# Quantising the squared-ReLU layer's first matrix first, and running its layer beside the last quantisation jobs, in an eight-core audio-tower kernel

## The chip, the cores and the metric

The kernel runs on the 8 cores of one Trainium2 chip. Each core has TensorE (PE), VectorE (DVE), ScalarE (ACT), GpSimd (POOL) and SyncE (SP), and 16 DMA engines. The metric is the device time of one execution on the slowest core, in microseconds. Every core does the same work on its own eighth of the batch; no core waits for another.

## The reference

The input has 64 sequences; each is cut into 10 overlapping patches of 128 values and embedded in 512 dimensions, so a core holds 8 sequences, T = 80 rows. Four layers follow, each an attention and a feed-forward part with a layer norm in front:

- L0: softmax attention with 32 heads, then a second attention (16 heads) with a mixture of 8 experts of width 352;
- L1: low-rank attention, then `relu(x @ fc.T)**2 @ proj.T` with fc and proj of 2048 x 512, both **int5-quantised inside the kernel**: for every block of 64 weights 16 shrink factors are tried, and the one with the least squared error is kept;
- L2: attention with 32 heads, then a SiLU feed-forward whose gate, up and down matrices are **ternary-quantised inside the kernel** (mean of the magnitudes of 64 weights as scale, then -1, 0 or 1), with an RMS norm before the down product;
- L3: attention, then a SiLU feed-forward with given ternary weights.

The part that the change touches:

```python
amax = jnp.max(jnp.abs(wb), axis=-1, keepdims=True)
for s in SHRINKS:                       # 16 candidates
    scale = base * s
    deq = clip(round(wb / scale), -15, 15) * scale
    err = sum((deq - wb) ** 2)          # keep the scale of the least err
h = h + squared_relu(layernorm(h), w_fc_q, w_proj_q)
```

## The kernel before

**Two threads.** The program is written as two lists of steps, `steps` (the main thread: all layers in order) and `quant` (the quantisation). Each step gives every engine its part, and `late_act`, `late_dve` parts stand in entries of their own (`Late`). Per engine a list of run lengths, `ORDER["pe"]`, `["act"]` and `["dve"]`, says how many entries of the one thread are issued before the other has its turn. This order is fixed in the program; an engine that waits at an entry holds all behind it. GpSimd runs `quant` first, then `steps`.

**Quantisation.** Work comes in jobs of 128 x 2048 weights (1 MB). Jobs 0 to 7 are int5: four of L1_pr (the projection), then four of L1_fc. Per job and candidate `Place` rounds on ScalarE (L1507; two candidates of jobs 4 to 7 on VectorE, L1516), `Differ` forms the error on TensorE in two halves of PSUM (L1545, L1552), `Squared` squares it on ScalarE (L1570), and `Sum` adds blocks of 64 on VectorE (L1589). Then `Choose` and `Dequant` (L1604 to L1637) run on VectorE, and `TurnHalf` transposes the job on TensorE (L1658) and copies it back on ScalarE (L1663). All jobs but the last are then stored to DRAM from ScalarE's queue (L1667) and loaded again as slabs; job 7 is kept in SBUF. The turn of job j stands one job's length behind its search.

Jobs 8 to 19 are ternary: L2_dn 0 to 3, then L2_gu in pairs 0, 4, 1, 5, ... `Narrow` writes the magnitudes and a bfloat16 copy on ScalarE (L1748, L1750) and then issues the load of the job two further into the float32 buffer that it has freed. `Magnitude` masks the signs on VectorE (L1763), `FoldMagnitude` adds magnitudes on TensorE (L1787) and VectorE (L1796 to L1801), `Half` is two times two instructions on VectorE (L1821, L1822; L1824, L1825), and `TurnWeights` transposes quarters on TensorE (L1704, L1705) and ScalarE (L1710). Four sets of buffers turn in a ring; jobs 8 to 15 are stored (L1713), 16 to 19 kept. A set counts as free when its job's store has landed.

**The squared-ReLU layer.** `mlp("relu2", ...)` runs four chunks of 512 hidden values. `Up` (L1133) multiplies by an fc job, `late_act` takes the ReLU (L1147), `late_dve` squares (L1176), `HidTurn` transposes on TensorE (L1214) and copies (L1224), `Down` (L1264) adds all 512 outputs of a chunk with a slab of the stored projection, and the last sum goes into h on VectorE (L1294). Chunk c's Up needs fc job c, here jobs 4 to 7. `hidT` has two buffers. The normalisation's scale is applied at the end (`LateScale`).

**The slab queue.** SyncE issues all weight slabs in program order into 5 places of 8 KB per partition (`RING`); each waits for the reader of its place and, for stored matrices, for the stores.

**Positions in the order, counted along the lists.** On TensorE the first score product of L1's attention stands behind candidate 9 of job 7, the L1 output projection behind candidate 15 of job 7, and the first `Up` of the squared-ReLU layer behind that job's last candidate. On VectorE the first score mask of L2's attention stands behind the second half of job 12.

## Time and profile before

| | us |
|---|---|
| runs shown | 814.00, 815.06, 826.17; median 815.06 |
| profiled execution | 813.27 |
| span of its slowest core | 811.5 (cores 807.7 to 811.5) |
| PE busy | 665.4 (82%) |
| DVE busy | 681.5 (84%) |
| ACT busy | 607.5 (75%) |
| POOL busy | 18.7 (2%) |

Busy time is the sum of an engine's instructions within the span; PE's matmuls overlap, so that a record of 0.59 us follows the one before by 0.43. A chain of waits follows from the last instruction back to what released each one. Releasers are inferred. Rows name an instruction by its line in the kernel.

### The profile page before, as it was taken

What the parts mean: (1) busy time and instruction counts of PE and PEld (TensorE: products, weight loads), DVE (VectorE), ACT (ScalarE), POOL (GpSimd) and SP (SyncE); (2) the same over time, 40 slices, a digit from 0 to 9 for tenths busy, and PEclk for the clock granted to TensorE, in tenths of its full rate; (3) what the DMA queues carried; (4) which work ended last, traced back from release to release, by engine and by line L of the source; (5) the groups of instructions that cost most, each with busy time, mean ns of one, the idle gap of its engine ahead of it and who ended that gap; (6) DMA issues with size and microseconds to landing.
All of it is one profiled execution on the core that took longest, in us unless ns stands there. A gap on an engine that the chain in (4) does not pass through costs nothing.

```text
span 811.5 us, 9191 instructions; the slowest of 8 cores (807.7 to 811.5 us)
## 1 busy us (share of the span) xinstructions
PE 665.4 (82%) x3283; PEld 317.6 (39%) x3283; DVE 681.5 (84%) x924; ACT 607.5 (75%) x632; POOL 18.7 (2%) x37
## 2 busy tenths in 40 slices
PE   4997997985775689899999989666997587977688
PEld 1333442421231334344444434223456555644343
DVE  4699999999999999899979989989768978965242
ACT  4999889898989989998998998894675466510110
POOL 4400000000000000000000000000000000000000
PEclk9999999998999999999999999997999698997699
DMA  7942032450140024146446425105879255588120
GB/s 209 309 160 97 1 133 75 146 165 0 61 140 1 0 54 139 55 150 209 149 147 211 132 96 214 48 0 189 281 201 278 98 181 192 169 274 261 40 78 9
DMA packets 41469, 108.58 MB, mean 134 GB/s; under 512 B 12064, under 2 KB 21072, under 8 KB 35792
## 3 DMA queue, kind: packets, MB, share of 16 engines
q1 hardware_dynamic: 16560, 77.58, 29.2%
q10 hardware_dynamic: 24864, 30.41, 12.0%
q8 instruction: 27, 0.44, 0.2%
q14 instruction: 18, 0.15, 0.1%
HBM read 96.28 MB, written 11.70 MB: 133 GB/s over the span
## 4 chain that ended last, share of the span: by engine, by line
PE 40%; DVE 37%; ACT 13%; issue 8%; DMA 1%; ACTq 0%; DVEq 0%
DVE errs L1589 15%; ACT w_err L1570 7%; PE bank L1133 7%; PE half L1545 6%; PE half L1552 6%; PE bank L1264 5%; PE bank L596 4%; ACT w_int L1507 3%; PE half L1133 2%; DVE compact L816 2%; PE bank L991 2%; DVE masked L812 1%; PE half L1542 1%; DVE w_int L1632 1%; PE half L1704 1%
## 5 line engine op out<-in xcount | busy, mean ns | idle before, releaser
L1589 DVE TENSOR_REDUCE errs<-w_err 128x32 f32<-128x2048 f32 x128 | 287.4, 2278 | 22.5 <-ACT w_err L1570 21.9
L1570 ACT ACTIVATE w_err<-half 128x1024 f32<-128x1024 f32 x256 | 252.8, 1057 | 32.4 <-PE half L1552 21.5
L1507 ACT ACTIVATE w_int<-w_ratio 128x2048 uint8<-128x2048 f32 x120 | 233.9, 1950 | 3.3 <-DVE w_ratio L1465 3.3
L1545 PE MATMUL half<-w_int,w_err 128*128 128x512 fp8e4 x480 | 147.8, 390 | 53.7 <-ACT w_err L1570 53.4
L1552 PE MATMUL half<-w_int,w_err 128*128 128x512 fp8e4 x512 | 157.1, 389 | 3.3 <-DVE w_int L1516 3.3
L1545 PEld LDWEIGHTS half<-w_int,w_err 128*128 128x128 bf16 x480 | 36.1, 99 | 150.2 <-ACT w_err L1570 123.2
L1552 PEld LDWEIGHTS half<-w_int,w_err 128*128 128x128 bf16 x512 | 50.7, 99 | 73.0 <-issue 14.3
L1133 PE MATMUL bank<-slab,xT 128*80 128x352 f32 (+1 forms) x176 | 62.5, 490 | 1.6 <-ACT xT L554 1.0
L596 PE MATMUL bank<-slab,xT 128*80 128x512 f32 (+4 forms) x128 | 51.3, 530 | 4.6 <-DVE rows L660 3.8
L991 PE MATMUL bank<-slab,oT 128*80 128x512 f32 x88 | 44.1, 628 | 2.7 <-ACT oT L926 2.7
L1264 PE MATMUL bank<-slab,hidT 128*80 128x512 f32 (+1 forms) x86 | 40.6, 593 | 0.0
L1542 PE MATMUL half<-w_ratio,c_ident 128*128 128x512 f32 x64 | 34.8, 670 | 4.3 <-ACT w_nat L1663 3.1
L1133 PEld LDWEIGHTS bank<-slab,xT 128*80 128x80 f32 x176 | 26.2, 154 | 26.1 <-issue 7.3
L596 PEld LDWEIGHTS bank<-slab,xT 128*80 128x80 f32 x128 | 19.2, 160 | 23.8 <-issue 17.6
L1704 PE MATMUL half<-ident,w_err 128*128 128x128 bf16 x144 | 22.0, 232 | 6.4 <-ACT w_err L1710 3.0
L1710 ACT CAST w_err<-half 128x512 bf16<-128x512 f32 x24 | 14.0, 585 | 14.7 <-PE half L1705 13.7
L991 PEld LDWEIGHTS bank<-slab,oT 128*80 128x80 f32 x88 | 13.1, 158 | 22.0 <-issue 14.7
L1704 PEld LDWEIGHTS half<-ident,w_err 128*128 128x128 bf16 x144 | 14.9, 105 | 15.9 <-issue 13.4
L1542 PEld LDWEIGHTS half<-w_ratio,c_ident 128*128 128x128 f32 x64 | 12.3, 210 | 19.9 <-issue 9.1
L919 PE MATMUL bank<-fullT,vbuf 80*64 80x80 f32 (+2 forms) x224 | 19.4, 265 | 0.6 <-ACT oT L926 0.6
L1465 DVE TENSOR_TENSOR w_ratio<-w_ratio,gstat 128x2048 f32<-128x2048 f32 x8 | 18.3, 2286 | 0.7 <-ACT w_ratio L1453 0.7
L554 ACT COPY xT<-bank 128x320 f32<-128x320 f32 x9 | 3.9, 430 | 20.1 <-PE bank L545 20.1
(276 smaller groups left out, 951.7 us busy)
## 6 DMA issues: line engine op xcount, KB each, us to landing
w_nat<-in_n_L_gu ACTq DMA_DIRECT2D x8, 1024.0 KB, 6.6
slab<-in_moe_d SPq DMA_DIRECT2D x8, 768.0 KB, 4.5
slab<-in_moe_g SPq DMA_DIRECT2D x8, 704.0 KB, 4.0
slab<-in_moe_u SPq DMA_DIRECT2D x8, 704.0 KB, 4.0
slab<-in_L0a_wq SPq DMA_DIRECT2D x4, 1024.0 KB, 15.1
slab<-in_L0a_wo SPq DMA_DIRECT2D x4, 1024.0 KB, 5.4
slab<-in_L0f_wq SPq DMA_DIRECT2D x4, 1024.0 KB, 4.7
slab<-in_L0f_wo SPq DMA_DIRECT2D x4, 1024.0 KB, 5.6
```

The costliest lines, as they stand in the source:

```text
L596: i = e.matmul(self.bank[0:T, c:c + n], src[0:kn, k, :], w[0:kn, k, :], start=(k == 0), stop=(k == len(kw) - 1))
L919: i = e.matmul(mix_bank.ap[p:p + dp, c * T:(c + 1) * T], vbuf[:, v * dp:(v + 1) * dp], self.turn.g[:, j, :], start=True, stop=True)
L991: i = e.matmul(self.bank[0:T, :], oT[:, self.at + c, :], self.slab.by_depth(D)[:, c, :], start=(self.at + c == 0), stop=(self.last and c = ...
L1133: i = e.matmul(o, x[:, k, :], rhs, start=(k == 0 and x is xs[0]), stop=(k == KC - 1 and x is xs[-1]))
L1264: i = e.matmul(acc_bank.ap[0:T, :], x[0:n, j, :], w[0:n, j, :], start=(self.first and j == 0 and x is xs[0]), stop=(self.last and j == len ...
L1507: e.activation(c.r, c.job.v, ACT.Relu, bias=QMAX, scale=-1.0 / c.n).then_inc(q_placed.sem, 1)
L1542: e.matmul(bank, ident[:, :], c.job.v[:, part], start=True, stop=False)
L1545: e.matmul(bank, take, c.before.r[:, part].bitcast(F8), start=False, stop=True, skip_group_check=True)
L1552: i = e.matmul(bank, add, c.r[:, part].bitcast(F8), start=False, stop=True, skip_group_check=c.k > 0)
L1570: e.activation(c.d[:, half * HALF:(half + 1) * HALF], halves[half][:, :], ACT.Square, bias=-c.lacks * c.n).then_inc(q_sq.sem, 1)
L1589: e.tensor_reduce(c.job.errs[:, c.k, :], by_group(c.d), AX, ALU.add).then_inc(q_read.sem, 1)
L1704: e.matmul(self.bank.ap[:, c:c + P], w[:, c:c + P], ident16[:, :], start=True, stop=False)
```

## The change

It renames jobs 0 to 3 to L1_fc and 4 to 7 to L1_pr. The squared-ReLU layer gets a function of its own: four `Up`s, `HidTurn`s with four `hidT` buffers (two of them in the 128-partition tile `full0`), then four turns of a quarter of job 6 (`TurnEarly`, through PSUM bank 2, in the main thread) in place of its `TurnHalf`s, four `Down`s of 384 columns with what jobs 4 to 6 stored, and `LastOutputs`: 16 products of the last 128 columns with job 7, kept in SBUF, and the sum into h.

Ternary jobs 10 to 19 are loaded straight to bfloat16 into their set by `NarrowLoad`, a DMA that converts, on GpSimd's queue; `Narrow` has then only the magnitudes on ScalarE, and `Magnitude` waits for the load, and for the store that last used its sign buffer. A set counts as free once its job is transposed. The load of job j + 4 is issued behind job j's last turns. The zero padding of L2's values (L744 to L748, one fill) moves from GpSimd to VectorE.

The order lists are new from their early part on. Counted along them as above: on TensorE the first score product of L1's attention stands behind candidate 6 of job 6, the projection behind candidate 12 of job 6, the first `Up` behind candidate 1 of job 7, the last quarter of job 6 behind candidate 11, the `Down`s behind candidate 15, and three of four parts of `LastOutputs` behind the fold of job 8, the last part behind that of job 9. On VectorE the layer's sum into h stands behind the second half of job 8, and the first score mask of L2's attention behind the second half of job 12.

```diff
+EARLY = INT5_JOBS - 2
+
+NATURAL = INT5_JOBS + 2
...
-        full = [sb(f"full{i}", [T, 8, T]) for i in range(2)]
+        wide = [sb(f"full{i}", [P, 8, T]) for i in range(2)]
+        full = [w[0:T, :, :] for w in wide]
...
-        hidT = [sb(f"hidT{i}", [P, KC, T]) for i in range(2)]
+        hidT = [sb(f"hidT{i}", [P, KC, T]) for i in range(2)] + [wide[0][:, i * KC:(i + 1) * KC, :] for i in range(2)]
...
-            def pool(self, e):
+            def late_dve(self, e):
                 if self.pad:
...
+                self.closes = width < D and turn.up.c == 3
...
-                w, ws = self.slab.by_depth(D), widths(self.up.n)
+                w, ws = self.slab.by_depth(self.width), widths(self.up.n)
...
-                        i = e.matmul(acc_bank.ap[0:T, :], x[0:n, j, :], w[0:n, j, :],
+                        i = e.matmul(acc_bank.ap[0:T, 0:self.width], x[0:n, j, :], w[0:n, j, :],
                                      start=(self.first and j == 0 and x is xs[0]),
-                                     stop=(self.last and j == len(ws) - 1 and x is xs[-1]))
+                                     stop=((self.last or self.closes) and j == len(ws) - 1 and x is xs[-1]))
...
+        class LastOutputs(Step):
+
+
+            def __init__(self, turns, job):
+                self.turns, self.job, self.late = turns, job, turns[0].up.late
+                self.weights = job.slab = Kept(job.w, job.turned)
+                self.at = job.j * P
+                self.done = self.weights.read = added.mark()
+                for t in turns:
+                    t.to.free = self.done
+                self.summed = acc_bank.free = summed.mark()
+
+            def pe(self, e):
+                for t in self.turns:
+                    e.wait_ge(*t.copied)
+                e.wait_ge(*self.weights.arrived)
+                for c, t in enumerate(self.turns):
+                    if c:
+                        yield
+                    for k in range(KC):
+                        at = (c * KC + k) * P
+                        i = e.matmul(acc_bank.ap[0:T, self.at:self.at + P], t.to.ap[:, k, :], self.weights.ap[:, at:at + P],
+                                     start=(c == 0 and k == 0), stop=(c == KC - 1 and k == KC - 1))
+                i.then_inc(added.sem, 1)
+
+            def late_dve(self, e):
+
+                e.wait_ge(*self.late.done)
+                e.wait_ge(*self.done)
+                e.scalar_tensor_tensor(out=h[:, :], in0=acc_bank.ap[0:T, :], scalar=self.late.square, in1=h[:, :],
+                                       op0=ALU.mult, op1=ALU.add).then_inc(summed.sem, 1)
+                e.wait_ge(*self.summed)
+
+        def squared_relu(norm):
+
+
+            up, turn, width, job = {}, {}, 3 * P, jobs[INT5_JOBS - 1]
+            stored_pr = [j.stored for j in jobs[INT5_JOBS - 4:INT5_JOBS - 1]]
+            for c in range(5):
+                if c < 4:
+                    up[c] = Up("relu2", c, MLP_CHUNK, [quantised_slab("L1_fc", c)], norm)
+                    steps.append(up[c])
+                if c >= 1:
+                    turn[c - 1] = HidTurn(up[c - 1])
+                    steps.append(turn[c - 1])
+                if c < 4:
+                    steps.append(Late(up[c]))
+                if c >= 1:
+                    steps.append(Late(turn[c - 1]))
+            for part in range(4):
+                emit(TurnEarly(jobs[EARLY], part))
+            for c in range(4):
+                part = stores["L1_pr"][:, c * SLAB:(c + 1) * SLAB].rearrange("p (k n) -> p k n", n=D)[:, :, 0:width]
+                dn = Down(turn[c], Slab(part, stored_pr), False, width=width)
+                steps.append(dn)
+            return emit(LastOutputs([turn[c] for c in range(4)], job)).summed
...
-                at = n % 3 if n < INT5_JOBS + 2 else (INT5_JOBS + n % 2) % 3
-                self.buf = nat_bufs[at]
-                self.w, self.load_free = self.buf.ap, self.buf.free
-                assert n < len(nat_bufs) or self.load_free
-                self.in_sem, self.half_in = nat_in[at].sem, None
-                self.arrived = nat_in[at].mark(16)
+                at, self.half_in = n % 3, None
+                if n < NATURAL:
+                    self.buf = nat_bufs[at]
+                    self.w, self.load_free = self.buf.ap, self.buf.free
+                    assert n < len(nat_bufs) or self.load_free
+                    arriving = nat_in[at]
+                else:
+                    arriving = set_in[n % 4]
+                self.in_sem, self.arrived = arriving.sem, arriving.mark(16)
...
+            def take_set(self):
+                self.set = sets.next()
+                self.sign_free = self.set.sign_free
+                self.set_free = [self.set.free] if self.set.free else [b.free for b in self.set.holders if b.free]
...
+        class NarrowLoad(Step):
+
+
+            def __init__(self, job):
+                self.job = job
+                job.take_set()
+
+            def pool(self, e):
+                job = self.job
+                for f in job.set_free:
+                    e.wait_ge(*f)
+                w = job.set.w
+                e.dma_start(w.rearrange("p (c i) -> p c i", i=D) if job.up else w, job.load).then_inc(job.in_sem, 16)
+
+        class TurnEarly(Step):
+
+
+            def __init__(self, job, part):
+                self.job, self.part = job, part
+                self.cols = slice(part * JOBW // 4, (part + 1) * JOBW // 4)
+                self.bank_free, self.turned, self.copied = turn_bank.free, early_turned.mark(), early_copied.mark()
+                turn_bank.free = self.copied
+
+            def pe(self, e):
+                e.wait_ge(*self.job.done)
+                if self.bank_free:
+                    e.wait_ge(*self.bank_free)
+                w = self.job.w[:, self.cols]
+                for c in range(0, JOBW // 4, P):
+                    t = e.transpose(turn_bank.ap[:, c:c + P], w[:, c:c + P], ident[:, :])
+                t.then_inc(early_turned.sem, 1)
+
+            def late_act(self, e):
+                e.wait_ge(*self.turned)
+                e.copy(self.job.w[:, self.cols], turn_bank.ap[:, :]).then_inc(early_copied.sem, 1)
+                if self.part == 3:
+                    e.wait_ge(*self.copied)
+                    e.dma_start(self.job.store, self.job.store_view(self.job.w)).then_inc(self.job.stored[0], 16)
...
-                    self.stored = job.stored = job.set.free = stored[job.matrix][job.number % 4].mark(16)
+                    self.stored = job.stored = job.set.sign_free = stored[job.matrix][job.number % 4].mark(16)
+                    job.set.free = self.turned
...
         class Narrow(Step):
-            next_job = None
-
             def __init__(self, job):
-                job.set = sets.next()
                 self.job = job
-                self.free = [job.set.free] if job.set.free else [b.free for b in job.set.holders if b.free]
-                job.narrow = job.buf.free = t_narrow.mark()
+                if job.number < NATURAL:
+                    job.take_set()
+                job.narrow = t_narrow.mark()
+                if job.number < NATURAL:
+                    job.buf.free = job.narrow
 
             def act(self, e):
-                e.wait_ge(*self.job.arrived)
-                for f in self.free:
-                    e.wait_ge(*f)
-                e.activation(self.job.set.mag, self.job.w, ACT.Abs)
-                yield
-                e.copy(self.job.set.w, self.job.w).then_inc(t_narrow.sem, 1)
-
-                if self.next_job:
-                    self.next_job.start_load(e)
+                job = self.job
+                e.wait_ge(*job.arrived)
+                if job.number < NATURAL:
+                    for f in job.set_free:
+                        e.wait_ge(*f)
+                    e.activation(job.set.mag, job.w, ACT.Abs)
+                    yield
+                    e.copy(job.set.w, job.w).then_inc(t_narrow.sem, 1)
+                else:
+                    e.activation(job.set.mag, job.set.w, ACT.Abs).then_inc(t_narrow.sem, 1)
...
-                e.wait_ge(*self.job.narrow)
+                e.wait_ge(*(self.job.narrow if self.job.number < NATURAL else self.job.arrived))
+                if self.job.sign_free:
+                    e.wait_ge(*self.job.sign_free)
...
-                e.wait_ge(*self.job.split)
+                e.wait_ge(*self.job.narrow)
...
-            todo = [(m, j) for m in ("L1_pr", "L1_fc") for j in range(4)]
+            todo = [(m, j) for m in ("L1_fc", "L1_pr") for j in range(4)]
...
-                if at % 16 == 0 and 2 <= at // 16 <= len(todo):
+                if at % 16 == 0 and 2 <= at // 16 < len(todo):
                     turns = [TurnHalf(made[at // 16 - 2], half) for half in range(2)]
+                elif at == 16 * len(todo):
+                    made[EARLY].turned_by_main()
+                    load.append((s + 2, coming[EARLY + 3]))
...
-                        narrow = Narrow(jobs[INT5_JOBS + j])
-                        quant.append(narrow)
-                        if j + 2 < len(todo):
-                            narrow.next_job = Job(*todo[j + 2])
+                        quant.append(Narrow(jobs[INT5_JOBS + j]))
+                    elif at == 1 and j < 2:
+                        quant.append(Magnitude(jobs[INT5_JOBS + j]))
+                        if j == 1:
+                            for k in (2, 3):
+                                quant.append(NarrowLoad(Job(*todo[k])))
...
+                        if at == 7 and j + 4 < len(todo):
+                            quant.append(NarrowLoad(Job(*todo[j + 4])))
...
-        pr_done = complete("L1_pr")
-        written = mlp("relu2", 4, MLP_CHUNK, lambda c: [quantised_slab("L1_fc", c)],
-                      lambda c: Slab(stores["L1_pr"][:, c * SLAB:(c + 1) * SLAB], pr_done), n)
+        written = squared_relu(n)
```

## Rows read from the trace of the kernel before

**Rows 1.** Stretches: length; busy us of PE, PEld, DVE, ACT, POOL; clock; DMA share, GB/s.

```profile
0.00:567.00 567.00, 465.73 (x1972) 200.03 (x1973) 520.02 (x586) 509.96 (x493) 18.47 (x36) 0.97 0.36 117
500.00:567.00 67.00, 46.42 (x241) 21.33 (x240) 62.40 (x61) 53.12 (x55) 0.00 (x0) 0.91 0.26 98
567.00:611.00 44.00, 42.08 (x248) 20.38 (x246) 29.10 (x51) 29.73 (x31) 0.00 (x0) 0.99 0.79 243
611.00:628.00 17.00, 13.56 (x140) 11.69 (x141) 15.87 (x42) 8.84 (x13) 0.20 (x1) 0.90 0.93 284
628.00:707.00 79.00, 61.72 (x579) 43.57 (x575) 69.66 (x126) 46.09 (x62) 0.00 (x0) 0.85 0.51 162
707.00:812.00 105.00, 82.30 (x350) 41.96 (x349) 46.88 (x122) 12.83 (x33) 0.00 (x0) 0.85 0.41 132
```

**Rows 2.** Chain of waits, 552 to 630 us: start, length, work.

```profile
569.29 0.70 DVE h L998
...
575.57 4.31 PE bank L1133 x10
...
610.25 0.76 DVE h L1294
...
628.62 0.88 DVE masked L812 x2
```

**Rows 3.** In order of time, 553 to 576 us: start, length, engine, line, operation.

```profile
551.41 4.47 DVE L1589 TENSOR_REDUCE errs<-w_err 128x32 f32<-128x2048 f32 x2
...
564.60 2.29 DVE L1637 TENSOR_TENSOR w_nat<-w_int,gstat 128x2048 f32<-128x2048 int16 x1
...
567.01 1.91 ACT L1748 ACTIVATE w_int<-w_nat 128x2048 bf16<-128x2048 f32 x1 [3.96 <-DVE w_nat L1637]
...
568.83 1.88 ACT L1750 CAST w_int<-w_nat 128x2048 bf16<-128x2048 f32 x1
...
569.09 1.91 PE L1658 MATMUL half<-c_ident,w_nat 128*128 128x128 f32 x16
...
572.42 1.94 ACT L1663 COPY w_nat<-half 128x1024 f32<-128x1024 f32 x2
...
573.65 0.20 DVE L529 TENSOR_SCALAR norm_scales<-norm_scales 80x1 f32<-80x1 f32 x1
...
574.51 1.07 PE L1787 MATMUL half<-w_int,ident 128*128 128x128 bf16 x16
```

**Rows 4.** By line, 567 to 708 us: count, busy us, mean ns, idle before.

```profile
L1710 ACT CAST w_err<-half 128x512 bf16<-128x512 f32 x24 | 14.0, 585 | 14.7 <-PE half L1705 13.7 <-ACT w_int L1750 0.9
...
L1821 DVE TENSOR_TENSOR w_err<-w_err,gstat 128x2048 bf16<-128x2048 bf16 x6 | 7.3, 1222 | 0.1
...
L1763 DVE TENSOR_SCALAR w_err<-w_err 128x2048 uint16<-128x2048 uint16 x6 | 4.1, 688 | 3.3 <-ACT w_err L1750 3.2
...
L1176 DVE TENSOR_TENSOR row_out<-row_tmp 80x512 f32<-80x512 f32 x4 | 2.7, 684 | 1.6 <-ACT row_tmp L1147 1.6
...
L1147 ACT ACTIVATE row_tmp<-bank 80x512 f32<-80x512 f32 x4 | 2.4, 592 | 6.1 <-PE bank L1133 5.7 <-ACT w_err L1750 0.5
```

**Rows 5.** ScalarE in order of time, 567 to 728 us.

```profile
595.14 0.54 ACTq L1713 DMA_DIRECT2D L_dn_store<-w_int  x1
...
605.85 1.92 ACT L1748 ACTIVATE w_int<-w_nat 128x2048 bf16<-128x2048 f32 x1
```

**Rows 6.** DMA issues, 545 to 628 us: count, KB each, us to landing.

```profile
slab<-L_pr_store SPq DMA_DIRECT2D x4, 1024.0 KB, 6.4
...
w_nat<-in_n_L_gu ACTq DMA_DIRECT2D x4, 1024.0 KB, 7.2
...
L_fc_store<-w_nat ACTq DMA_DIRECT2D x1, 1024.0 KB, 4.1
```

**Rows 7.** The page's DMA issues, whole span.

```profile
slab<-in_L0a_wq SPq DMA_DIRECT2D x4, 1024.0 KB, 15.1
```

More of the change, by code:

```diff
@@ L299, in build @@
         e_bufs, hid_bufs = tmp_bufs, out_bufs
-        g_bufs, u_bufs, hidT_bufs = (Ring([Buffer(b) for b in bufs]) for bufs in (hid_g, hid_u, hidT))
+        g_bufs, u_bufs, hidT_bufs = (Ring([Buffer(b[:, :, :] if bufs is hidT else b) for b in bufs]) for bufs in (hid_g, hid_u, hidT))
         slab_list, other_loads = [], []
@@ L2049, in build @@
         l3_loaded = Vectors(pairs=[(s, ins[n_]) for s, n_ in zip(l3_scales, ("l3_gate_s", "l3_up_s"))],
-                            after=[job.narrow for job in jobs[-2:]] + [jobs[INT5_JOBS - 1].slab.read])
+                            after=[job.narrow for job in jobs[INT5_JOBS:NATURAL]] + [jobs[INT5_JOBS - 1].slab.read])
         n = Norm(h[:, :], D, xT, written, "ln_rms", vec, 1e-24 / D, late=3)
```

26 lines of the change are left out of this document (15 added, 11 removed), and 33 rows, old and new, of the table ORDER.

## The prediction

> **What bounds the kernel now.** I read the busy table by stretch first, then the chain of waits between the stages it points to, then the instructions in order of time where the chain changes engine.
>
> The table cuts the span at the change's seams [rows 1]. Up to 567 us VectorE is busy 520.0 us and ScalarE 510.0 us: the int5 search saturates both, while TensorE works 465.7 us. In the search's last 67 us VectorE is still at 62.4, but ScalarE leaves 13.9 us idle and TensorE 20.6 us. Then comes the stretch the change is about, 567 to 611 us: VectorE 29.1 of 44, TensorE 42.1 of 44. From 611 to 707 VectorE is again at 85.5 of 96. The last 105 us hold only main-thread work.
>
> The chain says why [rows 2]. L1's attention adds into h at 569.3, almost when the search's last dequantisation ends (564.60 + 2.29 = 566.9 us) [rows 3]. After that the squared-ReLU layer runs alone, one float32 matmul record behind another at 4.31/10 = 0.431 us, and its h comes at 610.25. So 44.1 us lie between the last dequantisation and the end (611.0) of the layer. The first L2 score mask follows at 628.6: 61.7 us after the dequantisation.
>
> **The change, part by part.** The sum has four terms.
>
> *The search's end (T).* All that L1's attention and the new position of the ups move is moved by one job, about 67 us; that alone only re-sorts work. New ahead of T is: on VectorE four squarings, 2.7 us [rows 4], and the h-sum and norm of 569.29 to about 573.85, 4.6 us by the clock, some 4 busy [rows 2, 3]: together 6.7. On ScalarE four ReLUs, 2.4 us [rows 4]; four hidT copies and one xT copy, each at most a quarter copy's 0.58, so up to 2.9; and four quarter copies of 0.58 us for two half copies of 0.97 (1.94/2), 0.4 [rows 3, 4]: together up to +5.7. Each quarter turn waits on TensorE for the copy before it in the one bank, and the next candidate's differences stand behind it; they are spread over three candidates, one copy each. On TensorE 16 products with 512 outputs, each two records: 32 x 0.431 = 13.8 us, and three quarters of as much again for the narrow Downs, 10.3. TensorE's part has the 20.6 us of room of the last job, and its last 10.3 stand in the order behind the last candidate, where VectorE chooses and dequantises for 11 us (last sum 555.9, dequantisation 566.9 [rows 3]) and TensorE has nothing of the search. If that cover fails they cost up to 10.3. VectorE's 6.7 has no such cover, at 62.4 of 67. Bounds: 0 (it fits into idle time of the search, 47.0 us on VectorE) and 13.8 + 10.3 = 24 (TensorE work adds fully). I take 5, near the VectorE row: T moves from 566.9 to 571.9. The first load is now an fc tile of 2 KB pieces; it has the same bytes, and I cost it at nothing, bounds -1 and +2.
>
> *From T to the new h.* Narrow of job 8 needs T and takes 3.8 us on ScalarE [rows 3]; then mask, fold (1.07 on TensorE), half 0, mask of job 9 (whose narrowing ends at T + 9.6: 3.8 + two half copies 1.9 + 3.8) and half 1 stand ahead of the last sum on VectorE. A half is two instructions of 1.22 us, a mask 0.69 [rows 4]; from T + 9.6 one mask and one half remain, so that queue ends near T + 12.7. Behind the sum stand the norm and all later halves: a late last product would hold the ternary work too. TensorE has the 16 last products by then: each 128 of 512 columns, 2 x 0.431/4 = 0.22 us, 3.4 in all; bounds 1.9 (sixteen 128-column transposes took 1.91 [rows 3]) and 6.9 (a record's 0.431 each). They wait for the half copies at T + 5.8, and the last of them behind job 9's fold at T + 10.7, so they are hidden at either bound but the upper. h is ready at T + 13.5, against 44.1 before: 31 us less.
>
> *From h to the L2 scores.* Here most of the 31 is given back. The order on VectorE still has five jobs' halves (8 to 12) ahead of the first score mask, in both kernels. VectorE did 29.1 + 15.9 = 45.0 us between 567 and 628 [rows 1]; without the squarings, the L1 sum and norm it has 38 left. With 5.8 us of waits in the queue above (3.9 for the narrowing, 1.1 for the fold, 0.8 for job 9) 1.1 like those of 611 to 628 (17 less 15.9), and 0.7 for the fill of L2's padding that GpSimd did (no VectorE row; at most a mask's 0.69), scores come at T + 46. The lower bound is 38 + 5.8 = 44; the upper 38 / (29.1/44), the busy share of 567 to 611, = 57. I stay near the lower, as L2's heads and the halves are all ready work by then. So scores at 617.9 instead of 628.6: -10.7.
>
> *From there to 707.* VectorE works 69.7 of 79 us; ScalarE loses the cast to bfloat16, 1.89 us [rows 3], of ten jobs, six of them here. At most VectorE's idle 9.3 can go. I take 3.5, for the pieces in which the mask waited for the narrowing; bounds 0 and 9.3. The last 105 us keep their work: 0.
>
> *The queues.* GpSimd has no instruction in the windows from 500 on but one [rows 1]; behind a waiting load there stands only the next load. Job 8's last turned quarter was stored at 595.14 and job 12's narrowing began at 605.85 [rows 5]: 10.7 us, in which a load into the freed set must land. Loads of this size took 7.2 us at the median here, and 15.1 in the crowded start [rows 6, 7]. I cost it at nothing, bounds 0 and the third rival below. The new wait of a mask for the store of the job four before (4.1 us for twice the bytes) is covered by the same 10.7. On SyncE's queue the narrow slabs wait for job 6's store, the L2 weights behind them. The last quarter copy stands four candidates of 67/16 = 4.2 us and 13 us of last sum and dequantisation ahead of T, so 30 us; store 4.1 and four slabs of at most 6.4 one by one are 29.7, the first ready at T - 19, and the Downs start at T - 11: hidden, at worst a few us late.
>
> Here the Trainium skill speaks against the change: "SBUF — State Buffer", section "SBUF: two separate sides", says a DMA from GpSimd's queue has its descriptors written by GpSimd, which a two-port VectorE instruction locks out meanwhile. This trace has no such load; by the rule each would start later by a mask of 0.69 us at most, once per job, and the sum would stay.
>
> **The sum.** -10.7 - 3.5 = -14.2 (the 5 us at T are in the first term). The profiled execution took 813.3 us, span 811.5, so 799.1. The median of the runs shown, 815.06, is 1.8 above the profiled one; as a median I predict 801 us, 1.7% less. About 2% is what a measurement of this kernel can tell from no change; that edge is 799.
>
> **Rivals.**
> *The gain is kept almost whole.* VectorE then sets the end alone: from T to 707 its work is 45.0 + 69.7 - 7 = 107.7 us, and with 5.8 of waits that ends at 571.9 + 113.5 = 685.4 instead of 707: -21.6, or 793 us; 788 with T unmoved. For it: ScalarE is relieved, TensorE has 24 us less after T. Against it: the highest share of VectorE in any stretch here is 62.4 of 67. Chance 0.25.
> *The search swallows it.* TensorE or ScalarE binds in the last job once attention and ups stand inside it, T moves by 12 to 24 and the result is 808 to 820. For it: candidates already cost 53.1 us of ScalarE in 67, and sit close to their pace. Against: the room named. This also holds the case that the ups move but the end does not. Chance 0.22.
> *The loads on GpSimd's queue become the bound, slower.* A set is held about 28 us per job (567.01 to 595.14) plus its load L, and four sets turn: (L + 28)/4 per job. VectorE's own pace would be about 10 us, so it decides from L = 12; eight loads reuse a set, each us over 12 costs 8/4 = 2 us. At L = 15 it is 807, at L = 30, four times the median, 801 + 36 = 837: slower by 2.7%. It needs L over 27 for a loss of 2%. For it: a conversion in the transfer, which this trace shows nowhere. Against: a share of 0.51 of the DMA engines from 628 on [rows 1]. Chance 0.12, half of it beyond 831.
>
> **How the numbers follow.** My own case has 0.41, range 796 to 806. A chance of 0.80 is held from 790 to 816. Faster by over 2% (under 799): the first rival's 0.25 and a third of my case, 0.39. Slower by over 2% (831): 0.06. Within: 0.55.
>
> **What would show it.** In the changed trace: the last dequantisation ends at 567 to 577; the ups stand in the last job; h is summed 12 to 16 us behind it; the score mask comes 44 to 52 behind it, with VectorE over 85% busy; masks and narrowings of jobs 12 to 19 wait for no DMA. It is wrong if the ups' stretch shows TensorE full with ScalarE waiting for it (second rival), or ternary work waiting for w_nat's successors' loads (third).

## The result, and the profile after

The changed kernel takes **822.3 us** (821.3 to 823.6, three runs) against 815.1: a ratio of 1.0076, 95% interval 1.0051 to 1.010. I had predicted 801 and a range up to 816; it is slower, by less than 2%. Times below are medians over all runs of a kernel, and its ratio leaves out those runs in which the cores of one die showed a lower granted clock and took some per cent longer; where a median and a ratio differ, the ratio decides.

The busy table of its profiled execution (core 5; us, then the busy time of TensorE, its weight load, VectorE, ScalarE, GpSimd, the granted clock, the share of the DMA engines, GB/s), cut at jobs 2 to 7 of the search, each from one job's last dequantisation to the next, and then at the stages behind T:

```profile
core 5 of [0, 1, 2, 3, 4, 5, 6, 7], span 819.3 us
173.80:261.20 87.40, 65.73 (x274) 30.56 (x273) 83.12 (x135) 70.61 (x71) 0.00 (x0) 0.90 0.23 80
261.20:324.70 63.50, 56.03 (x231) 26.41 (x231) 59.31 (x66) 60.40 (x57) 0.00 (x0) 0.97 0.36 120
324.70:388.30 63.60, 61.69 (x238) 26.02 (x237) 56.38 (x41) 60.57 (x60) 0.00 (x0) 1.00 0.48 160
388.30:458.10 69.80, 65.28 (x263) 29.15 (x261) 65.18 (x78) 65.73 (x68) 0.00 (x0) 1.00 0.53 158
458.10:524.80 66.70, 50.41 (x255) 21.65 (x255) 65.15 (x77) 60.37 (x61) 0.00 (x0) 0.97 0.22 74
524.80:584.60 59.80, 44.72 (x175) 18.03 (x174) 47.72 (x30) 46.94 (x48) 1.27 (x2) 0.95 0.36 94
...
584.60:607.20 22.60, 15.48 (x102) 10.18 (x100) 7.41 (x10) 9.22 (x6) 0.00 (x0) 0.82 0.49 149
607.20:638.20 31.00, 22.61 (x214) 19.41 (x214) 28.82 (x61) 16.00 (x22) 2.25 (x3) 0.78 0.63 114
638.20:736.40 98.20, 83.17 (x708) 56.60 (x708) 84.79 (x158) 40.80 (x67) 3.70 (x5) 0.86 0.67 163
736.40:819.30 82.90, 63.40 (x246) 30.79 (x246) 33.94 (x91) 8.98 (x26) 0.00 (x0) 0.85 0.34 119
```

The same view of the kernel before (core 0):

```profile
core 0 of [0, 1, 2, 3, 4, 5, 6, 7], span 811.5 us
172.90:245.20 72.30, 49.28 (x185) 18.21 (x184) 69.10 (x94) 66.70 (x60) 0.00 (x0) 0.93 0.22 71
245.20:310.90 65.70, 46.71 (x221) 21.22 (x219) 63.58 (x72) 61.63 (x59) 0.00 (x0) 0.97 0.15 43
310.90:375.90 65.00, 60.28 (x250) 28.12 (x249) 61.34 (x68) 60.63 (x62) 0.00 (x0) 0.97 0.39 122
375.90:438.70 62.80, 60.55 (x235) 25.76 (x234) 56.24 (x42) 59.98 (x58) 0.00 (x0) 1.00 0.49 161
438.70:508.60 69.90, 65.38 (x266) 29.29 (x264) 65.28 (x79) 66.40 (x69) 0.00 (x0) 1.00 0.49 162
508.60:566.90 58.30, 37.72 (x205) 17.56 (x204) 53.97 (x54) 44.52 (x47) 0.00 (x0) 0.89 0.18 66
...
628.60:726.60 98.00, 78.12 (x676) 53.05 (x676) 81.98 (x156) 49.96 (x69) 0.00 (x0) 0.88 0.56 179
```

Read the first column of each row and VectorE's busy time. Job 2 lasts 87.4 us, with VectorE at 83.1, where it lasted 72.3: L0f's attention has come in beside L0a's tail. Jobs 3 and 4, which lost main-thread work, last 63.5 and 63.6 with VectorE at 59.3 and 56.4. T, the last dequantisation's end, comes at 581 to 586 us over the cores, 583.4 in the mean, not at the 571.9 of the prediction.

The last four rows of the changed kernel are the stages behind T: T to the new h, h to the first L2 score mask, mask to the h of L2's last layer, and the rest. The last row of the kernel before is its stretch from mask to that h.

In the first of them VectorE works 7.4 of 22.6 us; for the rest it waits. Over the cores this stage takes 14.4 to 22.6 us; 13.5 was predicted. What it waits for stands in the chain of waits of the changed kernel (start, duration, what; SPq is SyncE's queue), which answers to [rows 2]:

```profile
558.84 6.15 DMA L_pr_store<-w_nat
565.08 0.37 SPq L2230
...
566.70 24.02 DMA slab<-L_pr_store
590.85 5.35 PE bank L1275 x8
596.20 0.89 PE half L1734 x8
597.12 1.94 ACT w_nat L1739 x2
599.19 1.07 PE half L1907 x16
```

Job 6's store is issued 25.7 us ahead of T and lands 19.6 ahead of it, where the prediction had 30 and some 26. The four narrow slabs are issued behind it within 2 us and run beside each other; the last lands at 590.7, 6 us behind T, and job 7's turning halves (L1734) stand behind the last Down on TensorE. SyncE's queue had waited 46.3 us for that store, and each slab took in the median twice the 6.4 us of [rows 6] (DMA issues of core 5, 555 to 600 us: count, KB each, median us to landing; L2's wk and wv stood behind them and took 23.2 and 18.0):

```profile
slab<-L_pr_store SPq DMA_DIRECT2D x4, 768.0 KB, 12.9
L_pr_store<-w_nat ACTq DMA_DIRECT2D x1, 1024.0 KB, 6.1
```

Over the cores the last slab lands between 4.6 us ahead of T and 6.2 behind it. Where it lands 0.8 or more ahead, T to h is 14.4 and 14.8 us; where it lands 6.2 behind, 22.6.

### The profile page after: what moved, and what is told of

Same layout as the page of the kernel before. It is cut to its first block, busy times and chain, and to the rows that moved or that the text cites. A ratio compares the mean times of both kernels' runs of the same rounds, so it can differ in the third digit from the quotient of the medians.

```text
span 819.3 us, 9249 instructions; the slowest of 8 cores (806.5 to 819.3 us)
## 1 busy us (share of the span) xinstructions
PE 668.8 (82%) x3315; PEld 326.8 (40%) x3315; DVE 682.2 (83%) x925; ACT 589.5 (72%) x624; POOL 25.8 (3%) x46
## 4 chain that ended last, share of the span: by engine, by line
DVE 38%; PE 36%; ACT 13%; issue 7%; DMA 5%; SPq 0%; ACTq 0%; DVEq 0%
DVE errs L1665 13%; PE bank L1143 7%; ACT w_err L1646 6%; PE half L1621 5%; PE half L1628 5%; PE bank L1275 5%; PE bank L606 3%; DMA slab<-L_pr_store 3%; ACT w_int L1583 2%; PE bank L1001 2%; DVE compact L826 2%; PE half L1143 2%; DVE masked L822 1%; PE half L1618 1%; DMA w_nat<-in_n_L_fc 1%
## 5 line engine op out<-in xcount | busy, mean ns | idle before, releaser
L1143 PE MATMUL bank<-slab,xT 128*80 128x352 f32 (+1 forms) x184 | 65.9, 493 | 0.5 <-ACT xT L564 0.5
L1001 PE MATMUL bank<-slab,oT 128*80 128x512 f32 x88 | 41.9, 596 | 2.1 <-ACT oT L936 2.1
L1143 PEld LDWEIGHTS bank<-slab,xT 128*80 128x80 f32 x184 | 27.9, 153 | 26.8 <-issue 7.0
L1618 PE MATMUL half<-w_ratio,c_ident 128*128 128x512 f32 x64 | 32.9, 638 | 4.0 <-ACT w_nat L1739 2.6
L1820 PE MATMUL half<-ident,w_err 128*128 128x128 bf16 x144 | 23.1, 240 | 11.7 <-ACT w_err L1826 5.7
L1275 PE MATMUL bank<-slab,full 128*80 128x512 f32 (+2 forms) x46 | 23.8, 660 | 8.3 <-DMA slab<-L_pr_store 8.3
L606 PEld LDWEIGHTS bank<-slab,xT 128*80 128x80 f32 x128 | 19.2, 162 | 25.2 <-issue 19.9
L1826 ACT CAST w_err<-half 128x512 bf16<-128x512 f32 x24 | 14.0, 585 | 18.8 <-PE half L1821 18.6
L1739 ACT COPY w_nat<-half 128x1024 f32<-128x1024 f32 x14 | 14.2, 1021 | 9.9 <-PE half L1734 9.8
L1501 DVE TENSOR_REDUCE gstat<-w_nat 128x32 f32<-128x2048 f32 (+1 forms) x8 | 17.2, 2145 | 3.4 <-DMA w_nat<-in_n_L_fc 3.4
L1001 PEld LDWEIGHTS bank<-slab,oT 128*80 128x80 f32 x88 | 12.5, 151 | 18.2 <-issue 11.7
L1618 PEld LDWEIGHTS half<-w_ratio,c_ident 128*128 128x128 f32 x64 | 11.7, 197 | 18.6 <-issue 8.7
## 6 DMA issues: line engine op xcount, KB each, us to landing
slab<-in_L0a_wq SPq DMA_DIRECT2D x4, 1024.0 KB, 17.4
```

Source lines behind the costliest of these rows:

```text
L606: i = e.matmul(self.bank[0:T, c:c + n], src[0:kn, k, :], w[0:kn, k, :], start=(k == 0), stop=(k == len(kw) - 1))
L1001: i = e.matmul(self.bank[0:T, :], oT[:, self.at + c, :], self.slab.by_depth(D)[:, c, :], start=(self.at + c == 0), stop=(self.last and c = ...
L1143: i = e.matmul(o, x[:, k, :], rhs, start=(k == 0 and x is xs[0]), stop=(k == KC - 1 and x is xs[-1]))
L1275: i = e.matmul(acc_bank.ap[0:T, 0:self.width], x[0:n, j, :], w[0:n, j, :], start=(self.first and j == 0 and x is xs[0]), stop=((self.last ...
L1618: e.matmul(bank, ident[:, :], c.job.v[:, part], start=True, stop=False)
L1820: e.matmul(self.bank.ap[:, c:c + P], w[:, c:c + P], ident16[:, :], start=True, stop=False)
```

## Experiments

Two theories for T. A, placement: main-thread work that enters a full job is paid for, and work that leaves a job is not credited below some floor. B: the ups and quarter copies, that is, new work, made T late. For T to h: the wait for job 6's store, or the shape of the slabs' pieces. T and the job times below are read from each kernel's trace; the ratios are to the kernel before on the same chip. In the diffs, words between braces stand for the order lists, which are long, and `...` for code left out.

**The main thread pulled forward, alone.**

```diff
 kernel before
-ORDER = { the kernel before's lists }
+ORDER = { main thread up to L1's attention: the changed kernel's positions; behind it: as before }
```

> The kernel before, with one thing changed: the main thread's slices up to L1's attention stand where the changed kernel has them, one job earlier from job 2 on; the squared-ReLU layer still follows the search as before, the loads are as before. Theory A (placement): L0f's attention and L0a's tail meet in job 2 (VectorE main work 34.5 us there instead of 20.2), and ScalarE's 63.5 us a job lets jobs 3 to 7 win back little. Job 2 takes 85 to 88 us instead of 71.4, and the last dequantisation, 566.9 before, comes at 576 to 582, less than the changed kernel's 583 because no ups stand in job 7; the end is 8 to 14 us later, 823 to 829. Theory B (the added ups, quarter copies and fc-first layout made T late, the shift only re-sorts): T at 567 to 571, the end within 4 us of 815.

828.8 us, ratio 1.017 (1.0146 to 1.0195). Jobs 2 to 7 last 87.4, 63.9, 63.6, 69.9, 67.5 and 53.9 us on core 5, whose rows for jobs 2 and 7 are:

```profile
172.70:260.10 87.40, 65.77 (x274) 30.45 (x273) 83.08 (x136) 70.55 (x71) 0.00 (x0) 0.90 0.24 74
...
525.00:578.90 53.90, 25.75 (x114) 9.13 (x112) 45.20 (x27) 43.14 (x38) 0.00 (x0) 0.93 0.15 49
```

T comes at 576.5 to 580.3, 578.6 in the mean, against 566.6 in the kernel before. Theory A holds: 12 us of lateness come with the shift alone, and this costs more than the whole change does. The changed kernel's job 7 lasts 59.8 instead of 53.9: 5.9 us for all the new work in it, where I had put 5. (By the means of T it is 583.4 less 578.6, 4.8 us.)

**L0f alone pulled, and L0f with MoE.**

```diff
 kernel before
+ORDER: L0f one job earlier, all behind it as before        (pull_l0f)
+ORDER: L0f and MoE one job earlier, L1 as before           (pull_moe)
```

> The kernel before, with only the slices of L0f (its attention and projection) where the changed kernel has them, one job earlier; MoE, L1 and all behind stay where they were. Theory A (a job lasts as long as VectorE's work in it, but no less than some 63 to 64 us, so work that leaves a full job is paid where it arrives and not credited below that floor): job 2 takes 87 us instead of 71.4, job 3 falls from 65.9 to 63.5 and no other changes, so T goes from 567 to 579 to 581 and the end to 827 to 830, as in the run in which everything was pulled. Theory E (the loss came with MoE and L1 being pulled, whose products and low-rank norms share jobs with more of the search): T within 5 us of 567.

> The kernel before, with L0f and MoE one job earlier and L1 left where it was, so that a gap of main-thread work of about a job lies between them. Theory A: job 2 87, jobs 3 and 4 63.5 each, job 5 (only MoE's last products in it) 63 to 64, job 6 66 to 70, job 7 58: T at 573 to 579. If the floor were not there (VectorE's work alone, 51 to 56 us of search in a job), the jobs with little main work would take 56 to 60 us and T would come back to 567 to 570.

832.5 us, 1.0185 (1.0131 to 1.0238), T at 575.2 on one core and 579 to 581 on the others; and 828.1 us, 1.0152 (1.012 to 1.0184), T 575.5 to 579.6. Jobs 2 to 5 of the second (core 5):

```profile
core 5 of [0, 1, 2, 3, 4, 5, 6, 7], span 821.4 us
172.60:260.00 87.40, 65.79 (x275) 30.61 (x273) 83.12 (x136) 70.64 (x71) 0.00 (x0) 0.90 0.26 84
260.00:323.50 63.50, 56.02 (x232) 26.47 (x231) 59.29 (x66) 59.94 (x57) 0.00 (x0) 0.97 0.37 111
323.50:387.20 63.70, 61.78 (x239) 26.08 (x238) 56.46 (x42) 61.15 (x61) 0.00 (x0) 1.00 0.53 167
387.20:451.20 64.00, 53.69 (x212) 22.30 (x211) 55.14 (x38) 60.94 (x59) 0.00 (x0) 1.00 0.39 128
```

The last row, job 5, has only 55.1 us of VectorE's work and still lasts 64.0; with L0f alone pulled, job 3 had 54.9 and lasted 62.4. So there is a floor in these jobs: 62.4 to 64 us, at which ScalarE is busy 58.7 to 61 us and VectorE waits 6.5 to 8.4 us, all of it for ScalarE. It is no floor of the last job, which lasted 53.9 in the pulled kernel, with ScalarE at 43.1. The price of the shift is paid in job 2, by L0f alone.

With L0f alone pulled, job 4 took 63.4 us on core 0 but 67.4 to 67.7 on five others, which I had not expected. The program is the same on all of them, and the granted clock was not: 1.00 in that job on core 0 and 0.90 to 0.95 on the five. The same stretch on cores 0 and 5:

```profile
342.00:360.00 18.00, 14.47 (x65) 6.80 (x63) 12.74 (x23) 17.72 (x17) 0.00 (x0) 1.00 0.26 81
342.00:360.00 18.00, 13.83 (x46) 6.10 (x47) 8.94 (x20) 13.98 (x13) 0.00 (x0) 0.72 0.00 0
```

On core 5 TensorE ran at the lower of its two levels, 1.2 GHz, from 346.7 to 357.0 us, and at 2.4 GHz all through the job on core 0. Which was first, the lower clock or the thinner work, is not shown. Job 3 spreads in the same way, 63.5 us at a mean clock of 0.97 and 66.4 at 0.92, also between kernels that are alike up to there. A single T is good to 2 to 3 us for this reason.

**New lists for the changed kernel**, twice. First a strong one:

```diff
 changed kernel
-ORDER = { the changed kernel's lists }
+ORDER = { L0f stays in job 3; MoE and L1 catch up over jobs 4 to 7; no step, load or wait changed }
```

> The changed kernel with nothing changed but the three lists of runs: every step, instruction and load is the same, only the slices of the main thread up to the squared-ReLU layer stand elsewhere between those of the search (L0f's attention stays back in job 3, MoE and L1 catch up over jobs 4 to 7, and single slices move by a few places). Theory A (the miss at T is one of placement: VectorE overfilled in job 2, idle in 3, 4 and 7): job 2 takes 62 to 72 us instead of 87.4, no job over 72, T falls from 583 to 560-570, and the end from 822 to 801-809, below the kernel before. Rival B (the total work of the engines, the ups included, sets T, and a wait saved in one job comes back in another): T stays over 576 and the end over 814.

847.8 us, 1.0389 (1.0353 to 1.0426): my expectation was wrong. Job 2 did fall, to 65.2 us, but T went to 599 to 604. Its jobs 4 and 5 (core 2):

```profile
core 2 of [0, 1, 2, 3, 4, 5, 6, 7], span 837.4 us
308.10:381.90 73.80, 68.51 (x260) 32.41 (x259) 63.41 (x72) 59.60 (x60) 0.00 (x0) 0.93 0.44 142
381.90:466.70 84.80, 81.28 (x316) 36.67 (x314) 67.47 (x82) 67.71 (x75) 0.00 (x0) 1.00 0.62 193
```

MoE in fewer jobs fills TensorE: 81.3 of 84.8 us in job 5. The sections of the main thread load different engines, L0f's attention VectorE and MoE TensorE, so room on VectorE in MoE's jobs is not room for time. That explains job 5. Job 3, which has kept L0f, is full of VectorE (69.2 of 71.5 us on core 2). Jobs 4 and 6 grew by 6 to 10 us with TensorE at 68.5 of 73.8 and VectorE at 66.7 of 73.2. Over jobs 2 to 7 VectorE's work stayed at 376.8 us while the time went from 410.8 to 430.9. These lists also switch between the threads more than twice as often (321 run lengths for VectorE instead of 141), and what that costs was not separated.

**The slabs.** Three edits of where the Downs read, all with outputs that differ:

```diff
 changed kernel
-part = stores["L1_pr"][...][:, :, 0:width];   Slab(part, stored_pr)
+part = stores["L1_fc"][...][:, :, 0:width];   Slab(part, stored long before)      (slab_early)
+part = stores["L1_fc"][:, one run of 4 * width];  Slab(part, stored_pr + ...)     (slab_whole)
+part = stores["L1_fc"][:, one run of 4 * width];  Slab(part, stored long before)  (slab_both)
```

> The changed kernel, but the four narrow Downs read their 384 of 512 columns, with the same strides, from the fc store that was complete long before, and so wait for no store of job 6 (the layer's output is then another). Theory A (the wait): the slabs come during job 7, the Downs stand at their place, T to h falls from 20-22.6 us on the slow cores to 13.5-14.5 on all, and the end falls by 6 to 9 us, to 813-816. Theory B (strides): pieces of 1.5 KB are slow by themselves but early, so the time is the same as in A; they are told apart by the next run. Rival C: h comes earlier but L2's wk and wv, or ScalarE's copies, hold what follows: end unchanged within 2 us.

> The changed kernel, the four narrow slabs still waiting for job 6's store, but each read as one run of 6 KB per partition from the fc store instead of four pieces of 1.5 KB (the same bytes; the output is another). Theory A (the wait costs, not the pieces): slabs issued at 565-568 as now, landing some 10 to 12 us later, T to h 18 to 21 us, end within 2 us of 822. Theory B (pieces): the slabs land within 7 us of issue, T to h 14 to 16, end 5 to 7 us earlier.

> Both of the last two edits together: whole 6 KB runs, and no wait for job 6's store. Both theories: as slab_early within 1 us, 813-816, since slabs that are early hide their own duration. If it is faster than slab_early by over 2 us, the strided pieces also hurt other transfers.

817.4, 817.8 and 818.3 us (ratios to before 1.0016, 1.0033, 1.0039, each within 0.0017). Without the wait T to h is 13.8 to 15.0 us on every core; with the wait but whole runs it is 13.8 to 15.0 on six cores and about 19 on two. Either edit alone takes most of the cost, both together no more: it took the wait and the pieces together to be late, since the lateness only counts beyond what job 7 covers. My number for the pieces' theory was the nearer one. Then the same, with the true weights:

```diff
 changed kernel
-self.store = stores[matrix].rearrange("p (c n) -> p c n", n=D)[:, :, j * P:(j + 1) * P]
+row = 3 * P if matrix == "L1_pr" and j < 3 else D
+self.store = stores[matrix][:, 0:16 * row].rearrange("p (c n) -> p c n", n=row)[:, :, j * P:(j + 1) * P]
-part = stores["L1_pr"][:, c * SLAB:(c + 1) * SLAB].rearrange("p (k n) -> p k n", n=D)[:, :, 0:width]
+part = stores["L1_pr"][:, c * KC * width:(c + 1) * KC * width]
```

> The changed kernel, its output whole: the L1_pr store is laid out with rows of 384 columns, so that a narrow slab is one run of 6 KB per partition; the wait for job 6's store stays. From the run with whole slabs: T to h 14 to 19 us, end 817 to 819. If the end stays at 822, that run's gain came from the place it read (a store written long before), not from the shape of the pieces.

**815.8 us**, 1.0008 (0.9986 to 1.0029): level with the kernel before, and 5.5 us under the changed kernel by the two ratios. T to h is 13.8 to 14.9 on all cores. The last slab, issued as before some 19 us ahead of T, now takes 9.8 to 17.4 us over the cores instead of 14.1 to 24.0. The slabs of core 6 land in:

```profile
slab<-L_pr_store SPq DMA_DIRECT2D x4, 768.0 KB, 10.0
L_pr_store<-w_nat ACTq DMA_DIRECT2D x1, 1024.0 KB, 5.1
```

With the strong lists and the packed store together:

> Both edits, the new lists and the packed store. If the two costs are independent the end is 4 to 5 us below the run with the new lists alone: 797 to 804. If the new lists already copy job 6's last quarter early enough for the slabs to land in time, there is no difference between the two runs.

845.4 us, 1.0364 (1.0328 to 1.040); 2 us under the strong lists alone by the ratios, half of what was expected, and T unchanged (602.3 in the mean of both). T to h is 10.3 to 10.7 us on three cores but 16.5 to 18.2 on five; in these lists the store is issued only 22 to 24 us ahead of T. A gentle new order on the packed store:

```diff
 packed store
+ORDER = { single slices of the main thread moved by a few places, no section by over a third of a job }
```

> The kernel with the packed store, with single slices of the main thread moved by a few places between those of the search, in all jobs, and no section moved by more than a third of a job (the first new lists squeezed MoE, and job 5 took 84.9 us with TensorE busy 78.7 of 85: moving VectorE's surplus out of job 2 made TensorE the bound there). Theory A (T can be lowered by placement where no engine is filled past its job): job 2 takes 80 to 85 us, the others as before or 1 to 3 us less, T at 568 to 578, the end at 800 to 811. Rival B (job 2's 87 us can't be lowered without the same amount coming back later, as the first lists showed): T not under 581, the end not under 813.

828.8 us in the median, but a ratio of 1.0054 (1.0029 to 1.008), which is about 821 us. Job 2 took 84 to 85, but job 1 went from 64.2 to 68.7 and T to 585 to 589. Rival B of that text holds.

**Two candidates of job 3 placed by VectorE.**

```diff
 packed store
-DVE_JOBS, DVE_PLACES = range(4, 8), (5, 11)
+DVE_JOBS, DVE_PLACES = range(3, 8), (5, 11)
```

> The kernel with the packed store, and in job 3 two of sixteen candidates are placed by VectorE instead of ScalarE, as in jobs 4 to 7. If ScalarE alone sets job 3's 63.5 us (VectorE busy 58.6 of 63 there), two of its 1.9 us instructions fewer shorten job 3 to 60 to 62 us, T by 2 to 3 us, and the end to 812 to 814. If TensorE or the waits between the engines set it, job 3 stays at 63.5 and the end at 815.8.

820.4 us, 1.0036 (1.0017 to 1.0054). Job 3 did not get shorter; it went to 68.0 to 69.8 us. ScalarE's and TensorE's rows for it, 258 to 328 us of core 4 (busy, mean ns of one, then the idle time ahead and what ended it):

```profile
L1647 ACT ACTIVATE w_err<-half 128x1024 f32<-128x1024 f32 x30 | 29.5, 1031 | 9.2 <-PE half L1629 7.7 <-DVE errs L1666 0.9 <-ACT w_nat L1740 0.5
L1629 PE MATMUL half<-w_int,w_err 128*128 128x512 fp8e4 x58 | 19.1, 414 | 4.5 <-DVE w_int L1593 4.5
```

The placing (L1593) stands behind other work in VectorE's order; TensorE waits 4.5 us for it and ScalarE then 7.7 for TensorE, against none and 1.7 in the packed kernel. The granted clock of job 3 was also lower, 0.90 to 0.92 against 0.92 to 0.97, and the two are not separated. So this edit did not test the floor: that ScalarE alone sets it is neither shown nor excluded, and whether new lists around the edit would gain was not tried.

**Three of four up products left out** (the output differs).

```diff
 changed kernel, Up, kind "relu2"
+if k == 0: one matmul, start and stop;  k = 1, 2, 3: none
```

> The changed kernel, with one of the four products in each of the four squared-ReLU up projections (4 instead of 16 matmuls of 512 columns, about 10 us less on TensorE in job 7; the output is another). If the ups' TensorE time is hidden, as I predicted, T stays within 1.5 us of 583 and the end within 2 of 822. If TensorE's share of the new work is what made T 5 us later than the shift alone did (584.1 against 578.8 us on core 0), T falls to 578 to 580 and the end by 3 to 6 us.

822.1 us, 1.0065 (1.0042 to 1.0088); T 582.6 to 586.7. The ups' TensorE time is hidden, as predicted. The 5.9 us in job 7 lie in VectorE's row: it works 47.7 us there against 45.2 in the pulled kernel, 2.5 more, and idles 12.1 against 8.7, 3.4 more, nearly all of it ahead of sums that wait for a square of ScalarE (11.7 against 8.2). ScalarE is busy 46.9 us against 43.1. Which of its new instructions make the squares late was not tried.

**ScalarE's casts put back**, as dummy copies.

```diff
 changed kernel, Narrow of jobs 10 to 19
-e.activation(set.mag, set.w, ACT.Abs).then_inc(t_narrow.sem, 1)
+e.activation(set.mag, set.w, ACT.Abs);  e.copy(set.more, set.w).then_inc(t_narrow.sem, 1)                   (extra_cast)
+e.activation(set.mag, set.w, ACT.Abs).then_inc(t_narrow.sem, 1);  e.copy(w_nat[2][:, :], w_nat[2][:, :])    (late_cast)
```

> The changed kernel, with one more 2048-column bfloat16 copy on ScalarE in each of the ten ternary jobs whose cast the change took away, behind the magnitudes and ahead of the signal that the fold waits for, so that ScalarE's work is as before. My prediction counted 3.5 us for its absence between 628 and 707 us; by that the end comes 3 to 5 us later, 825 to 827. Rival (ScalarE's relief bought nothing, VectorE's queue sets the pace): within 1.5 us of 822.

> The changed kernel, with one more copy of 128x2048 on ScalarE in each of the ten later ternary jobs, as in the run that cost 22 us, but behind the signal to the fold, so that nobody waits for its result. Theory C (what cost there was latency, ScalarE's copy standing between the magnitudes and the fold that VectorE waits for): the end within 3 us of 822, VectorE's wait for the fold near 2.3 us as in the changed kernel, not 11.8. Theory D (it was ScalarE's load: the copies of turned weights come later, TensorE and then VectorE wait for those): 835 to 845 again.

844.1 us, 1.0334 (1.0292 to 1.0377), and 842.9, 1.0298 (1.0258 to 1.0338). Both my numbers and the rival's for the first were far off: ten copies of 1.9 us, 19 us in all, cost 21 and 18 us by the ratios. Theory D holds in the second run: it is load in ScalarE's queue, not the position ahead of the signal. Mask to h in that kernel (core 7), to set beside the 98.2 us row above:

```profile
core 7 of [0, 1, 2, 3, 4, 5, 6, 7], span 840.4 us
646.00:755.50 109.50, 84.50 (x708) 59.22 (x708) 84.97 (x158) 53.43 (x75) 3.70 (x5) 0.86 0.57 142
```

ScalarE does 12.6 us more and the stage lasts 11.3 us longer, although ScalarE is busy for under half of it. The waits show the way: TensorE waits 15.5 us there for ScalarE's copies of turned quarters (L1826), against 6.0 in the changed kernel, and VectorE then 7.5 us for two folds of TensorE, against 1.0. The kernel before has as many casts, 50.0 us of ScalarE, in 98.0. That its lists were laid around them, and those of the changed kernel were not, is my reading and was not tried; in any case putting work back here does not measure what taking it away brought.

## Why the prediction was wrong, step by step

The profiled execution was predicted at 799.1 us and took 821.3, 22 us more. Cut at the prediction's own stages, with the span of the slowest core (5) and the means over the cores:

| | predicted | core 5 | mean |
|---|---|---|---|
| T | 571.9 | 584.6 | 583.4 |
| T to h | 13.5 | 22.6 | 19.1 |
| h to the score mask | 32.5 | 31.0 | 31.2 |
| score mask to the end | 179.4 | 181.1 | 180.5 |
| span | 797.3 | 819.3 | 814.1 |

The 179.4 is the 182.9 us of the kernel before's core 0 less the 3.5 of the prediction.

- **T: +11.5 us in the mean, +12.7 on core 5, the step that failed.** "All that L1's attention and the new position of the ups move is moved by one job, about 67 us; that alone only re-sorts work" is false: the shift was put at nothing and cost 12 us by itself. The sum of VectorE's work came out as written, 6.7 predicted and 376.9 less 369.5 = 7.4 us measured over jobs 2 to 7, but those jobs took 410.8 instead of 394.0 us. I summed the search where it has to be read job by job: each of jobs 2 to 6 lasts at least the larger of VectorE's work and a floor of 62.4 to 64, and up to 5 us more. Job 2 was charged 15.1 us; jobs 3 and 4 gave back 3.6; job 5, with L1's low-rank part in it, grew by 7.0, and job 6 shrank by 3.2. The rows of the kernel before had it: job 2 at 69.1 of 72.3, and job 5 at 56.2 of 62.8. My price for the new work, 5 us, came out (4.8 by the means of T, 5.9 in job 7), and so did the cover of the ups; what makes it up, 2.5 of VectorE's work and 3.4 of waits for ScalarE, is not what I had reasoned.
- **T to h: 13.5 predicted, 14.4 to 22.6 measured; 5.5 us at the end by the packed store.** "Hidden, at worst a few us late" failed in its start, not in its sum. The four slabs needed 25.7 us from the store's landing to the last one's, running beside each other, where four times 6.4 one by one are 25.6. But the last quarter copy and the store behind it came at T - 25.7 and not T - 30, and the store took 6.1 us and not 4.1. That makes 6.3 of the 6.5 us by which the last slab missed its place in the sum. "A few us late" also left out who stands behind the Downs, job 7's halves and through them the sum. 25.6 was no price of these pieces, though, and its agreement is luck: 6.4 us was that of a single slab of whole runs in an emptier stretch, and with whole runs the same start is early enough. With the packed store T to score mask is 45.5 to 46.0 us on all cores, and 46 was predicted.
- **h to the score mask: 1.3 to 1.5 us less than predicted.** The first score mask stands ahead of job 12's second half in the changed kernel, not behind it as the list of positions has it: 18 instructions of halves are done between T and the mask, and 20 in the kernel before, where I had counted the same five jobs in both. TensorE's granted clock was 0.82 and 0.78 in the two stages behind T, against 0.99 and 0.90 before. The prediction has no term for it, and none shows here.
- **Mask to the end: -3.5 predicted, -0.9 in the mean of the cores (181.4 to 180.5).** The relief was real but was met by work: between mask and the h of L2's last layer VectorE's idle time fell from 16.0 to 13.4 us, and its work rose from 82.0 to 84.8, the half of job 12 among it.
- **The rivals.** The kept gain did not occur; the line held against it, that VectorE's highest share in any stretch is 62.4 of 67, fails too, as job 2 shows with 69.1 of 72.3. "The search swallows it" had the right range for T (12 to 24 us) and the wrong engine and place: it named TensorE or ScalarE in the last job; it was VectorE in job 2. The loads on GpSimd's queue were never the bound. On core 5 those of L2_gu landed in 7.5 to 7.7 us in the median, and on all cores in 6.2 to 10.4, under the 12 from which they decide. The first two, of L2_dn, went beside the slabs and took 10.0 to 16.1, but nobody waited for them. Behind T one ScalarE wait of 1.5 us at most ends with such a load, and no VectorE wait does.

```profile
w_err<-in_n_L_gu POOLq DMA_DIRECT2D x6, 512.0 KB, 7.5
w_int<-in_n_L_gu POOLq DMA_DIRECT2D x2, 512.0 KB, 7.7
```

The Trainium skill's rule that I weighed ("SBUF — State Buffer", section "SBUF: two separate sides") would make each of these loads start later by a mask of 0.69 us at most, by my estimate. The trace agrees with it, once: on cores 0, 1, 2 and 7 a VectorE mask (L1883) begins 0.28 to 0.33 us into GpSimd's issue of the first L2_gu load, and the issue then lasts 1.26 to 1.32 us and ends 0.3 us behind the mask. On the other four cores the same mask begins 0.63 to 0.72 us into the issue, which lasts 0.76, and the issues of all other L2_gu loads last 0.74 to 0.76. On core 0:

```profile
612.93 1.26 POOL L1757 DMA_DIRECT2D w_int<-in_n_L_gu  x1 [36.49 <-PE half L1821]
...
613.21 0.68 DVE L1883 TENSOR_SCALAR w_err<-w_err 128x2048 uint16<-128x2048 uint16 x1
```

It cost nothing, as no engine waited for that load.

What stays open: which engine or wait makes the floor of a job, why ScalarE's squares come later in job 7, what part the granted clock has in the jobs that spread between cores, and whether other lists could lower T. Both new sets of lists that I made failed, so no version here beats both kernels; the packed one is level with the kernel before.

## What to carry to other kernels

Where engines meet in a loop of stages, moving work to another stage is not neutral: cut the busy table at the stages, take in each at least the larger of its work and its floor, and price the move as what the receiving stage grows less what the giving one can still shrink. Check every engine for that, since the sections moved load different ones. A transfer that must end inside a cover is priced from the moment at which it can really start, by pieces of its own shape with its neighbours in flight, and its lateness by who stands in order behind its reader.

## What the runs showed of the hardware

- Four reads of 768 KB each from DRAM, issued together right behind a 1 MB store: the last took 14.1 to 24.0 us over the cores as 1.5 KB pieces and 9.8 to 17.4 as 6 KB runs.
- An engine busy 41 of 98 us was no free room: 12.6 us more on it cost 11.3.
- 512 KB loads that convert to bfloat16 on the way, from GpSimd's queue, landed in 7.5 us in the median of core 5, close to the 7.2 of the plain megabyte loads of [rows 6]; beside the slabs they took 10.0 to 16.1.
- GpSimd's issue of such a load took 0.74 to 0.76 us, and 1.26 to 1.32 where a 128x2048 uint16 mask of VectorE began 0.3 us into it.
- The same job of the same program took 63.4 us on a core whose granted clock stayed at 2.4 GHz, and 67.4 to 67.7 on five cores whose mean clock in it was 0.90 to 0.95 of that.
